# A fused attention, FFN and experts kernel: another order of the work beside the scores, the rounded maximum on GpSimd, late key copies by DMA, the last expert block by token tiles

**Profiler page.** The page is one execution under the profiler, slowest core; times in us unless marked ns, Lnnn a source line. Parts: engine busy times, 40 slices in busy tenths (PEclk is TensorE's granted clock), DMA queues, the critical chain, the costliest instruction groups (busy, mean ns, idle before and its releaser), DMA issues.

```text
span 902.4 us, 13877 instructions
## 1 busy us (share of the span) xinstructions
PE 750.4 (83%) x5252; PEld 477.4 (53%) x5252; DVE 614.5 (68%) x1112; ACT 520.0 (58%) x689; POOL 387.3 (43%) x422
## 2 busy tenths in 40 slices
PE   2766787777767778878788998799999999999993
PEld 1443333333323323233257776687778788778882
DVE  5798877999979999998325774767855554452211
ACT  1465668677887578888973545545424434433332
POOL 3005487008700322000024756548558566656763
PEclk9898769899989799999999999999999999999997
DMA  4000101000000000100000100041011011011000
GB/s 104 1 1 3 47 1 48 1 2 1 25 24 1 1 1 1 47 2 1 1 1 1 46 24 24 1 164 46 25 53 65 1 48 47 24 48 47 24 0 23
DMA packets 18417, 23.21 MB, mean 26 GB/s; under 512 B 2960, under 2 KB 16784, under 8 KB 17328
## 3 DMA queue, kind: packets, MB, share of 16 engines
q1 hardware_dynamic: 18352, 22.34, 7.5%
HBM read 20.17 MB, written 2.16 MB: 25 GB/s over the span
## 4 chain that ended last, share of the span: by engine, by line
PE 48%; DVE 30%; ACT 11%; issue 6%; POOL 3%; SPq 1%; DMA 0%; ACTq 0%; POOLq 0%; DVEq 0%
DVE pmax L778 17%; ACT pexp L865 5%; PE pair L1489 5%; PE pair L1491 5%; PE pair L1490 5%; PE pair L1452 4%; PE pair L993 4%; PE pair L1453 4%; PE pair L1454 4%; PE pair L975 3%; PE tail L1012 2%; PE pair L1483 2%; PE pair L1484 2%; DVE pmax L773 1%; PE tail L1522 1%
## 5 line engine op out<-in xcount | busy, mean ns | idle before, releaser
L778 DVE TENSOR_REDUCE pmax<-pair 128x2 f32<-128x1024 f32 (+2 forms) x290 | 304.3, 1098 | 34.8 <-PE pair L975 21.1
L865 ACT ACTIVATE pexp<-pair 128x1024 bf16<-128x1024 f32 x273 | 272.7, 1022 | 74.6 <-PE pair L999 37.3
L1326 DVE TENSOR_TENSOR act<-act,pair 128x512 f32<-128x512 f32 x96 | 65.8, 685 | 183.0 <-ACT act L1239 182.7
L1170 POOL TENSOR_TENSOR hid<-act,hid 128x512 fp32r<-128x512 f32 x96 | 125.3, 1306 | 127.4 <-ACT hid L1211 127.4
L993 PE MATMUL pair<-qmt,kz 64*128 64x512 bf16 (+3 forms) x640 | 120.4, 376 | 44.0 <-DVE pmax L778 35.8
L975 PE MATMUL pair<-kz,qt 64*128 64x512 bf16 (+3 forms) x640 | 123.6, 388 | 33.2 <-ACT pexp L865 17.7
L1211 ACT ACTIVATE hid<-act 128x512 fp32r<-128x512 f32 x96 | 60.5, 630 | 142.7 <-POOL act L1199 118.3
L1199 POOL TENSOR_TENSOR act<-act,wb 128x512 f32<-128x512 f32 x64 | 88.2, 1379 | 47.0 <-DVE act L1326 47.0
L665 POOL TENSOR_TENSOR sdb<-veb,half 128x4 bf16<-128x4 bf16 x12 | 12.3, 1024 | 223.1 <-DVE veb L709 223.1
L1239 ACT ACTIVATE act<-pair 128x512 f32<-128x512 f32 x96 | 56.9, 593 | 69.2 <-PE pair L1491 40.0
L993 PEld LDWEIGHTS pair<-qmt,kz 64*128 64x128 bf16 x640 | 35.8, 95 | 110.2 <-issue 96.2
(11 more groups left out here) (206 smaller groups left out, 1413.1 us busy)
## 6 DMA issues: line engine op xcount, KB each, us to landing
wb<-router_rows SPq DMA_DIRECT2D x8, 1024.0 KB, 4.7
stage<-in_wg SPq DMA_DIRECT2D x8, 256.0 KB, 2.6
stage<-in_wu SPq DMA_DIRECT2D x8, 256.0 KB, 2.9
stage<-in_wd SPq DMA_DIRECT2D x8, 256.0 KB, 5.1
out_x<-x SPq DMA_DIRECT2D x4, 512.0 KB, 2.9
x<-in_x SPq DMA_DIRECT2D x4, 256.0 KB, 3.2
stage<-in_w1t SPq DMA_DIRECT2D x2, 512.0 KB, 3.9
stage<-in_w3t SPq DMA_DIRECT2D x2, 512.0 KB, 3.8
```

Source lines behind the costliest of these rows:

```text
L778: ins = nc.vector.tensor_reduce(pmax[s % 2][:, R * t + pr:R * t + pr + 3:2, c], ps[:, :, at:at + w], AX.X, ALU.max)
L865: nc.scalar.activation(pexp[n % PEXP][:, :, 0:w], pair[score_no[it] % 3][:, :, 0:w], ACT.Exp, scale=DH ** -0.5).then_inc(S["exp_done"], 1)
L1170: g.tensor_tensor(hid[n % 3][1][:], act_s[n % 3][:], hid[n % 3][0][:].bitcast(F32), ALU.subtract).then_inc(S["lo_done"], 1)
```

**Old kernel.**

| what | us |
|---|---|
| median of 3 runs | 906.14 (903.21 to 906.6) |
| the profiled execution: its time | 904.9 |
| the profiled execution: its span | 902.4 |
| busy PE / DVE / ACT / POOL | 750.4 / 614.5 / 520.0 / 387.3 |

**Computes.**

```python
x = x + ln(attn(ln(x)))      # bf16, causal, 16 heads of 16, 4 key heads, rope
x = x + ln(ffn(ln(x)))       # silu(x W1.T) * (x W3.T), Walsh-Hadamard, W2.T
x = x + ln(mix(ln(x)))       # x @ (Wr + Wc) + bias, decay matrices built from 2 vectors
x = x + ln(experts(ln(x)))   # 8 experts of 256 hidden, dense, with router weights
# attention:
attn = where(causal, q @ k.T * D**-0.5, min)
p = softmax(attn.astype(float32)).astype(bf16)
out = (p @ v) @ Wo
# experts:
h = silu(x @ Wg[e]) * (x @ Wu[e])
out = sum_e weights[e] * (h @ Wd[e])
```

**Modification.**

- A table, `BESIDE`, with places by pass and exp tile, replaces the conditions for the side work; the projections of blocks 2 and 3 begin one pass earlier, the ropes, the decay matrices (in four parts) and the weights' preparation are spread over passes, and the post-attention layernorms of blocks 1 and 2 go to pass 15. Each block has its own `ybf`.
- GpSimd in place of VectorE writes the rounded maximum and its rest into the queries.
- The keys of blocks 2 and 3 are copied once by ScalarE into `kstack`; four DMAs put them into the zero-padded `kz`, which GpSimd clears.
- In stage 2 the down products use the high parts first and wait for the low parts only then. The last expert block accumulates with tokens on the partitions, so that its copy and transposes fall away; its residual sums and stores go by tiles; VectorE scales the last two units.

```diff
+QKV_AT = {0: (1, 1), 3: (2, 0), 7: (3, 3)}
+BESIDE = {
+    0: [(1 + t + ROPE_AFTER, ("rope", 1, t)) for t in range(TB)],
+    1: [(1, ("ln_stats", ("in", 2))), (2, ("decay", 0)), (3, ("ln_apply", ("in", 2)))],
...
+    5: [(1, ("rope", 2, 3)), (9, ("decay", 2))],
+    6: [(1, ("ln_apply", ("post", 0))), (1, ("x1", 0)), (9, ("decay", 3))],
+    7: [(1, ("prep13", 0)), (5, ("prep13", 1)), (9, ("rope", 3, 0))],
...
+    15: [(7, ("ln_stats", ("ffn", 0))), (8, ("ln_stats", ("post", 1))), (9, ("ln_apply", ("ffn", 0))),
+         (10, ("ln_apply", ("post", 1))), (10, ("x1", 1)), (11, ("x1T", 0)), (12, ("ln_stats", ("post", 2))),
+         (14, ("ln_apply", ("post", 2))), (14, ("x1", 2))],
+}
...
-            at(8, ("ln_stats", ("post", qb - 1)))
-            at(10, ("ln_apply", ("post", qb - 1)), ("x1", qb - 1))
+            if qb == 1:
+                at(8, ("ln_stats", ("post", 0)))
...
+        for i, it in BESIDE.get(s, ()):
+            at(i, it)
...
+                elif it[0] == "max_end":          # GpSimd
+                    k = end_no[it]
+                    pool.wait_ge(S["max_joined"], k + 1)
...
+                    link(nc.gpsimd.tensor_copy(q[:, :, :, DH], negm[k % 2][:, :, some]))
+                    nc.gpsimd.tensor_tensor(q[:, :, :, DH + 1], negm[k % 2][:, :, some], q[:, :, :, DH], ALU.subtract
+                                            ).then_inc(S["negmax_ready"], 1)
...
-                    link(nc.vector.tensor_copy(q[:, :, :, DH], negm[:, :, some]))
-                    nc.vector.tensor_tensor(q[:, :, :, DH + 1], negm[:, :, some], q[:, :, :, DH], ALU.subtract
-                                            ).then_inc(S["negmax_ready"], 1)
...
+                    if b >= 2:                    # kT on ScalarE
...
+                        cp(kstack[:, 2 * h:2 * h + 2, :], misc_bf_of(it)).then_inc(S["misc_drained"], 1)
+                        continue
...
+                    for r in range(R):            # SyncE
+                        sp.dma_start(kz[HP * r:HP * (r + 1), :, r % 2, B * b:B * (b + 1)],
+                                     kstack[HP * r:HP * (r + 1), :, :]).then_inc(S["kz_loaded"], 16)
...
             def down(n):
-                pe.wait_ge(S["lo_done"], n + 1)
+                pe.wait_ge(S["hi_done"], n + 1)
...
+                if n >= NU - UB:
+                    for t in range(TB):
+                        x = hi[:, P * t:P * (t + 1)]
+                        mm(acc_tok[:, t, :], x, whi, start=(u == 0 and t % 2 == 0), stop=False)
+                        mm(acc_tok[:, t, :], x, wlo, start=False, stop=False)
+                    pe.wait_ge(S["lo_done"], n + 1)
+                    for t in range(TB):
+                        m = mm(acc_tok[:, t, :], lo[:, P * t:P * (t + 1)], whi, start=False,
+                               stop=(last and t % 2 == 1))
+                    m.then_inc(S["down_done"], 1)
+                    return
                 for c in range(KC):
-                    mm(acc[:, c, :], whi, hi[:], start=(u == 0), stop=False)
-                    mm(acc[:, c, :], whi, lo[:], start=False, stop=False)
-                    m = mm(acc[:, c, :], wlo, hi[:], start=False, stop=last)
+                    mm(acc[:, c, :], whi[:, P * c:P * (c + 1)], hi[:], start=(u == 0), stop=False)
+                    mm(acc[:, c, :], wlo[:, P * c:P * (c + 1)], hi[:], start=False, stop=False)
+                pe.wait_ge(S["lo_done"], n + 1)
+                for c in range(KC):
+                    m = mm(acc[:, c, :], whi[:, P * c:P * (c + 1)], lo[:], start=False, stop=last)
```

More of the change, by code:

```diff
@@ L75 @@
 NU = NU0 + NB * UB
+BY_VECTOR = 2
 def heads_at_once(s):
@@ L131, in pv_groups @@
     return groups
+QKV_AT = {0: (1, 1), 3: (2, 0), 7: (3, 3)}
+BESIDE = {
+    0: [(1 + t + ROPE_AFTER, ("rope", 1, t)) for t in range(TB)],
+    1: [(1, ("ln_stats", ("in", 2))), (2, ("decay", 0)), (3, ("ln_apply", ("in", 2)))],
+    2: [(0, ("zero", 2)), (3, ("ln_stats", ("in", 3))), (3, ("decay", 1))],
+    3: [(4, ("ln_apply", ("in", 3))), (4, ("rope", 2, 0))],
+    4: [(1, ("rope", 2, 1)), (9, ("rope", 2, 2))],
+    5: [(1, ("rope", 2, 3)), (9, ("decay", 2))],
+    6: [(1, ("ln_apply", ("post", 0))), (1, ("x1", 0)), (9, ("decay", 3))],
+    7: [(1, ("prep13", 0)), (5, ("prep13", 1)), (9, ("rope", 3, 0))],
+    8: [(1, ("zero", 3)), (3, ("rope", 3, 1)), (9, ("rope", 3, 2))],
+    9: [(2, ("rope", 3, 3)), (9, ("prep13", 2))],
+    10: [(2, ("prep13", 3)), (10, ("hadamard", 0))],
+    11: [(5, ("w2T", 0, 0)), (7, ("w2lo", 0, 0)), (9, ("w2T", 0, 1)), (11, ("w2lo", 0, 1))],
+    12: [(12, ("hadamard", 1))],
+    13: [(5, ("w2T", 1, 0)), (7, ("w2lo", 1, 0)), (9, ("w2T", 1, 1)), (11, ("w2lo", 1, 1))],
+    15: [(7, ("ln_stats", ("ffn", 0))), (8, ("ln_stats", ("post", 1))), (9, ("ln_apply", ("ffn", 0))),
+         (10, ("ln_apply", ("post", 1))), (10, ("x1", 1)), (11, ("x1T", 0)), (12, ("ln_stats", ("post", 2))),
+         (14, ("ln_apply", ("post", 2))), (14, ("x1", 2))],
+}
 def attention_plan():
@@ L183, in attention_plan @@
             at(7, ("y", qb - 1, 1))
-            at(8, ("ln_stats", ("post", qb - 1)))
-            at(10, ("ln_apply", ("post", qb - 1)), ("x1", qb - 1))
[L186 to L216, removed]
+            if qb == 1:
+                at(8, ("ln_stats", ("post", 0)))
+        if g == 2 and qb + 1 < NB:
+            at(KEYS if qb else 0, ("kT", qb + 1, 0))
+            at(KEYS + 2 if qb else 1, ("kT", qb + 1, 1))
+        if s in QKV_AT:
+            nb, base = QKV_AT[s]
+            at(base, ("xT", nb))
+            for t in range(TB):
+                at(base + t + 1, ("qkv", nb, t))
+        for i, it in BESIDE.get(s, ()):
+            at(i, it)
         for i in range(n):
@@ L286, in after_experts @@
     def after_experts(b):
+        if b == NB - 1:
+            return [([("ls", ("z", b))], STATS), ([("lf", ("z", b))], 1), ([("add", ("z", b)), ("store", b)], 1)]
         return [([("evac2", b)], 1), ([("yT2", b)], 1), ([("ls", ("z", b))], STATS),
@@ L441, in sandwich_kernel @@
         side = sb(r2, "side", [P, 2], F32)
+        kstack = sb(r2, "kstack", [P, G, B], BF16)
         qkv = sb(r2, "qkv", [P, TB, NQKV], BF16)
@@ L475, in sandwich_kernel @@
         attT = sb(r2, "attT", [P, KC, B], BF16)
-        ybf = sb(r2, "ybf", [P, TB, D], BF16)
+        ybf_of = [sb(r2, f"ybf{i}", [P, TB, D], BF16) for i in range(NB)]
         pmax = [sb(r2, f"pmax{i}", [P, TB * R, NB], F32) for i in range(2)]
-        negm = sb(r2, "negm", [P, TB, R], F32)
+        negm = [sb(r2, f"negm{i}", [P, TB, R], F32) for i in range(2)]
         rsum = sb(r2, "rsum", [P, TB, R], F32)
@@ L488, in sandwich_kernel @@
                 "xn_ready roped "
-                "kz_first q_first "
+                "kz_first q_first kz_loaded zeroed "
                 "max_full max_read exp_full exp_done "
-                "negmax_ready pv_done o_evac "
+                "max_joined negmax_ready pv_done o_evac "
                 "misc_full misc_drained "
@@ L495, in sandwich_kernel @@
                 "gu_full silu_done mul_done scaled hi_done lo_done down_done "
-                "acc_evac back_full back_drained "
+                "z_tile z_added acc_evac back_full back_drained "
                 "stats_ready rstd_ready normed tok_ready added "
@@ L537, in sync_stage1 @@
             for it in plan1:
-                if it[0] == "prep13":
+                if it[0] == "kT" and it[1] >= 2 and it[2] == 1:
+                    b = it[1]
+                    sp.wait_ge(S["misc_drained"], misc_no[it] + 1)
+                    sp.wait_ge(S["zeroed"], b - 1)
+                    for r in range(R):
+                        sp.dma_start(kz[HP * r:HP * (r + 1), :, r % 2, B * b:B * (b + 1)],
+                                     kstack[HP * r:HP * (r + 1), :, :]).then_inc(S["kz_loaded"], 16)
+                elif it[0] == "prep13":
                     j = it[1]
@@ L542, in sync_stage1 @@
                     else:
-                        sp.wait_ge(S["wm_ready"], 1)
+                        sp.wait_ge(S["wm_ready"], KC)
                     m, kc = divmod(j, KC)
@@ L611, in gpsimd_stage1 @@
                     b = it[1][1]
+                    ybf = ybf_of[b]
                     k = lnb[("ln_stats", it[1])]
@@ L623, in gpsimd_stage1 @@
                     xb = x1[:, TB * it[1]:TB * it[1] + TB, :]
-                    nc.gpsimd.tensor_tensor(xb, xb, ybf[:], ALU.add).then_inc(S["x1_ready"], 1)
+                    nc.gpsimd.tensor_tensor(xb, xb, ybf_of[it[1]][:], ALU.add).then_inc(S["x1_ready"], 1)
                 elif it[0] == "ln_stats":
@@ L633, in gpsimd_stage1 @@
                     rope(pool, link, *it[1:])
+                elif it[0] == "max_end":
+                    s, h = it[1:]
+                    qb, g = divmod(s, G)
+                    some = slice(0, R) if heads_at_once(s) == R else slice(h, h + 3, 2)
+                    k = end_no[it]
+                    pool.wait_ge(S["max_joined"], k + 1)
+                    if h:
```

(117 more changed lines are left out.)

**Effect.** Faster: a run takes 1.4% less time than it did.

| | median us | ratio to before, 95% interval |
|---|---|---|
| before | 904.75 (903.21 to 906.6, 4 runs) | |
| after | 891.31 (889.07 to 893.97, 4 runs) | 0.9855 [0.9826, 0.9884] |

The change takes 13.4 us off the 904.75 us (the forecast counted its 15 us from 906.14, the median of the first three runs). The profiled execution took 890.79 us with a span of 889.0; busy PE 740.5, DVE 607.8, ACT 513.8, POOL 396.8 us.

A forecast was written before the change was run, and what follows sets the result against it. VectorE was taken to set the pace while the scores run; 12 of 16 us leaving it were counted, plus net 3 us at the end: 15 us, giving 891 us, 8 times in 10 between 876 and 905.

The forecast's parts named there:

- VectorE sets the pace while the scores run, so what leaves it there shortens the stage almost one for one: Score stage: VectorE busy 47.43 of 50 us; removed work shortens it almost one for one until ScalarE, some 10 us per 50 later.
- Moving the small operations on the maximum to GpSimd frees 11 us: Score passes: writing rounded maximum and rest into the queries, 4.1 and 5.7 us, with gaps about 11 us, leaves VectorE.
- Two post-attention layernorms at 2.5 us each give 5 us: Two of four post-attention layernorms move behind the last maximum: statistics 1.4 us a block, estimated 2.5 with small operations.
- The key copies by DMA gain nothing: Key copies: they relieve ScalarE, which has room, so no gain was counted.
- The end gains 3 us: Last block: copy (1.03 us) and transposes (1.08 us) fall away, an estimated 3 us more saved, matmuls 24.0 for 21.8; net 3.
- the estimate from the mixing matmuls (0.125): Last block: 24 matmuls 256 wide took 3.0 us, 0.125 us each, so 192 take 24.0 us.
- its 21.8 us for 96: Last block: the 96 matmuls 512 wide, replaced by 192 that are 256 wide, were put at about 21.8 us.
- GpSimd holds a maximum behind its long work: ten times 3.6 us: Strongest way to slower: 3.6 us waits in ten of sixteen passes hold the exponentials, giving 927 us; slower by over 0.5%: 0.12.

**Why the prediction was right.**

The forecast was 891 us, the measured time 891.31. **The main cause of the gain is that three layernorms left VectorE's list while it set the pace: with them alone put back, the kernel took 903.37 us against 891.31 (and 904.75 before).** The direction and the pacing engine were right. That the total came out so close is luck: the maximum gave far less than counted, the layernorms far more, and the key copies cost what nobody had counted, and these misses nearly cancelled.

- *VectorE sets the pace while the scores run, so what leaves it there shortens the stage almost one for one.* Right for the layernorms. With the three put back alone, VectorE had 2.1 us more to do in pass 12 and 3.8 us more in pass 14 (VectorE busy 36.71 for 34.59 and 29.33 for 25.54 us), and the passes grew by 2.7 and 3.6 us. At their new place, in pass 15, where VectorE had 23.6 of 29.5 us free, 8.0 us more of VectorE made the pass only 2.0 us longer than before.
- *Moving the small operations on the maximum to GpSimd frees 11 us.* This is the term that failed. With them back on VectorE alone the kernel took 892.35 us: they were worth 1.0 us, inside the spread. The sum took a mean for what each pass pays. In 12 of 15 passes of the kernel before, the two operations took 0.43 or 0.44 us together, and three passes in which GpSimd was busy at the same time (1.06 to 1.87 us) drew the mean up to 0.65 us. So a pass without a wait shortens by only 0.4 us, and one late maximum in pass 10 (a 5.24 us gap) took most of the sum back.
- *Two post-attention layernorms at 2.5 us each give 5 us.* The size was right where they stood, the sum was not. With the maximum on VectorE, putting the two back made their passes 2.6 us longer each, but the whole kernel 6.5 us (898.85 against 892.35 us), because another pass, which holds no layernorm, grew by 3.4 us and pass 15 shrank by 2.0. And a third layernorm, before the first FFN of block 0, moved from pass 14 to pass 15 as well and was left out of the sum: all three measured 12.1 us with the maximum on GpSimd. Part of that is a wait that arises only there: at its old place one layernorm keeps GpSimd busy when a maximum comes, and VectorE stands still for 3.8 us.
- *The key copies by DMA gain nothing.* They cost 5.8 us: with ScalarE writing the keys directly the kernel took 885.52 us. ScalarE's relief brought no gain, as forecast, but the copy's landing was put on the path: the first score products of block 2 waited 4.6 us for it, though they read only older keys. And since SyncE works through its list in order, the key DMAs held back the load of the weights behind them by about 16.5 us, GpSimd began the Hadamard step of the weights that much later, and the maximum of pass 10 found it busy.
- *The end gains 3 us.* Right: 2.8 us with the last expert block put back (894.12 us). The 256-wide matmuls started 0.12 us apart, as the estimate from the mixing matmuls (0.125) had it; the 512-wide ones, for which the sum names no row, started 0.227 us apart before, which gives its 21.8 us for 96.
- *GpSimd holds a maximum behind its long work: ten times 3.6 us.* The mechanism was right, the count wrong: in the changed kernel one long wait of this kind, 4.7 us, stands in the trace, in pass 10, and a short one in pass 1, where the maximum waited 1.6 us behind the clearing of the keys' tile. At 15 of the 17 hand-overs GpSimd was idle, waiting for the maximum.

Terms taken one at a time: layernorms 12.1, maximum 1.0, end 2.8, key copies -5.8, together 10.1 of 13.4 us; high parts first made no difference that the times can tell. The terms do not add up strictly: the late maximum of pass 10 lowers the second and the fourth, and the first holds the 3.8 us wait that needs the maximum on GpSimd. What is left over, the places of projections, ropes and weight preparation and what the parts do to each other, was not isolated.

TensorE's granted clock is up in the same passes (0.92, 0.96 and 0.95 before, 1.00 after in passes 8, 12 and 14) and falls again to 0.90, 0.96 and 0.90 with the layernorms put back. Little of these passes is left for it to explain: with the layernorms back they grew by 12.8 us, of which VectorE's added work is 8.0 us and its wait behind GpSimd 3.8. But part of that wait ran at a low clock (0.57 from 220 to 224 us, after TensorE had been busy for 0.18 of 3.00 us), so the clock's share is small there and not known exactly.

**What to carry to other kernels.**

Where one engine sets the pace, ask of each piece of its work whether it must lie in that stretch at all: moving three layernorms to a place where the engine idles was worth more than handing small operations of every pass to another engine. Before a mean duration goes into a sum, look at single instances in the stretch that counts: a few long ones can make up much of the mean. When work goes to an in-order engine, look at what stands ahead of it at the moment it is needed, and follow that back through the queues: a DMA put into SyncE's list for one purpose can delay a load for another, and with it an engine that neither seemed to touch. A copy that frees an engine with room to spare is no gain, and if its result is needed at once, its landing time is new on the path.

**What the hardware showed.**

- The two operations of 16 values a partition took 0.20 and 0.23 us on VectorE in 12 of 15 passes of the kernel before, and up to 0.89 and 1.33 us in the three passes in which GpSimd worked at the same time; with the maximum back on VectorE and two layernorms at their old places, one pair took 1.31 and 1.33 us beside GpSimd's Hadamard step of the weights. On GpSimd they took 0.25 and 0.27 us. The Trainium skill, GPSIMD Engine Reference, section 4.1 Engine selection, puts GpSimd at about half of VectorE's speed for elementwise work on two inputs; at this size the subtraction, which has two inputs, shows less (0.27 against 0.23 us). A layernorm's long subtraction takes 924 ns on GpSimd for 256 values.
- Four key DMAs of 128 KB, issued from 152.58 us on, let the first product start at 157.28 us: 4.7 us from the first issue to use, though each lands 2.6 us (median) behind its own issue. Issuing the four took 2.69 us.
- A wait stands in the issuing engine's list and holds what comes after it: the weights' load went out at 261.16 us behind the keys, and at 239.84 us without them, in a trace that was 4.8 us ahead there. The Trainium skill, DMA: Bandwidth & Descriptors, section Anatomy of one DMA — SWDGE (gpsimd) path, says that a semaphore wait happens on the issuing sequencer before dispatch; these DMAs are issued by SyncE and not by GpSimd, and the trace agrees for them.
- After TensorE had idled 4.59 us in pass 6, its granted clock was 0.50 (its lower level, 1.2 GHz) from 157.28 to 163.00 us, and its pair of score products took 0.61 us where such a pair took 0.39 with the full clock.
